# Queries of the second attention projected in three steps, and the padding of its values written earlier

## The chip, the cores and the metric

One program runs on all 8 cores of one Trainium2 chip. The metric is device microseconds of the slowest core; a lower number is better. Each core has TensorE (PE, matrix products, with PEld for its weight loads), VectorE (DVE), ScalarE (ACT), GpSimd (POOL) and SyncE (SP, which only issues DMAs here). Each engine works through its own list of instructions in order; semaphores order work between engines.

## The reference

Two post-norm transformer layers over four sequences of 512 tokens of width 256, in float32:

```python
x = layernorm(x + attn0(x))      # 32 query heads, 8 key heads of 64, rotary, causal
x = layernorm(x + ffn0(x))       # Hadamard-mixed gated MLP, 1024 wide
x = layernorm(x + attn1(x))      # 16 heads of 16, causal
x = layernorm(x + ffn1(x))       # 8 experts, top 2, and a shared MLP

# attn1
q, k, v = split(x @ w_attn, 3)               # 16 heads of 16 each
att = softmax(where(causal, q @ k.T / 4, -inf))
y = (att @ v) @ w_proj
```

The change touches the third line's queries and values only.

## The kernel before

Two cores share a sequence. Up to the first feed-forward layer each works out what it needs of all 512 tokens. In the second attention each core has keys and values of all 512 tokens (four tiles of 128, `TT`), but queries of its own 256 tokens only (`TO`, in two strips, `OWN`). Every float32 product is made from rounded parts: a matrix and its rest after rounding, in three products (`BY_WEIGHT`, `TERMS`), so a 256-wide contraction takes six matmuls.

The 16 heads of 16 columns are padded to 32 rows each, so four heads (`HPG`) make a group of 128 rows, and there are four groups (`G1`). Keys and queries come out of TensorE turned: a group on partitions, tokens along the row, 256 tokens of a group in half a PSUM bank (512 floats). Two groups make a pair.

The order of the work is written out by hand, engine by engine. Around the change it is this.

- GpSimd, end of the first feed-forward layer (line 1147 on): for each half of the tokens it takes the reciprocal root for the layer norm (`root`, recorded at line 218), waits until VectorE has chosen the core's own rows (`own_dve`), and then subtracts one step of expert weights (`rest_w2`, line 1130). In the second attention it first writes zeros into the padded columns of the values `v` (line 1452, semaphore `padded`), then spreads the queries into one copy per head with the other heads' rows zeroed (`single`, line 1457): four instructions for the four heads of group 0, then one for group 1; groups 2 and 3 follow behind a step of expert weights.
- TensorE (line 1216 on): it turns the second half of the tokens and the core's own rows, then projects the keys of pair 0 (`project_keys`, line 892), the queries of pair 0 (`project_queries(0)`, twelve matmuls, line 1231), and the values (line 899). Then the scores of head 0 and head 1 (`score`, line 1249, four matmuls a head), the queries of pair 1, and the loop over heads: scores two heads ahead, transposes of the probabilities (line 1262), products with the values (line 1284).
- ScalarE (line 1331 on): two copies of turned rows, then a wait for `padded`, the first half of the values (`take_values(0)`, line 1345), the rounding of the keys of pair 0 (`round_keys`, line 905), the first part of the queries of pair 0 (`round_queries`, line 1340), the other half of the values, and the exponentials (line 1352).
- VectorE (line 1388 on): the rests of the turned rows, the rest of the keys (`rest_keys`, line 911), the join of the query pair (`join_queries`, line 1399), the maxima of the scores (line 1406).

The eight PSUM banks are shared out in turn. Bank 0 holds the turned own rows, then the queries of pair 0, and then strip 0 of the scores of even heads. Bank 1 holds the turned second half of the tokens, and then strip 1 of the scores of even heads. Bank 6 holds the keys of pair 0 (second half of the tokens), then the queries of pair 1.

Of the kernel before, what the change touches and what calls it, by code (L numbers as in the profile page):

```python
# [7 lines left out]
ALU = mybir.AluOpType  # L8
# [72 lines left out]
def build(nc, x_rows, x_cols, w_qkv0, w_o0, w_ug, w_dp, ws_dp, cols_ffn, w_qk1, w_v1, w_o1, w_router, w_experts,  # L81
          c_ident, c_had, c_rope, c_mask, c_own_mask, c_own, c_experts, c_rest, c_heads, out):
    with ExitStack() as ctx:
        def sem(name):
            return ctx.enter_context(nc.semaphore(name))

        def sb(name, shape, dt=F32, at=ctx):
            return at.enter_context(nc.sbuf_tensor(name, shape, dt))
# [831 lines left out]
        with ExitStack() as room:  # L920
            w2_late = [sb(f"w2_late{n}", [P, W2_LATE, D], F32R, room) for n in range(2)]
            w2_raw = sb("w2_raw", [P, W2_RING, W2_STEP, D], at=room)
        sb("hidden_room", [P, 2, MT, T])
        normed1 = sem("a1_normed")
        product_ready0, out_done0, normed0 = sem("f0_product_ready"), sem("f0_out_done"), sem("f0_normed")
        new_turned, new_rounded, new_ready = sem("new_turned"), sem("new_rounded"), sem("new_ready")
# [2 lines left out]
        def first_ffn():  # L929
# [197 lines left out]
            def gpsimd(pool):  # L1127
                def rest_w2(n):
                    pool.wait_ge(w2_rounded, n + 1)
                    pool.tensor_tensor(w2_of(1, n), w2_room(n), w2_of(0, n).bitcast(F32), ALU.subtract).then_inc(w2_split, 1)  # L1130

                for u in range(MT):
                    pool.wait_ge(rounded, u + 1)
                    pool.tensor_tensor(hidden[1][:, u, :], product[:, u % 2, :], hidden[0][:, u, :].bitcast(F32),
                                       ALU.subtract).then_inc(hidden_ready, 1)
                    if u == 2:
                        pool.wait_ge(a1_rounded, 1)
                        pool.tensor_tensor(w_a1[1][:], a1_raw[:], w_a1[0][:].bitcast(F32),  # L1138
                                           ALU.subtract).then_inc(a1_split, 1)
                    if u == 3:  # L1140
                        pool.wait_ge(a1_rounded, 2)
                        pool.tensor_tensor(w_router2[1][:], router_raw[:], w_router2[0][:].bitcast(F32),
                                           ALU.subtract).then_inc(a1_split, 1)
                rest_w2(0)
                rest_w2(1)
                for n in range(2):
                    root(pool, n, var_ready, rstd_ready)
                    pool.wait_ge(own_dve, 4 + 2 * n)
                    rest_w2(2 + n)

            return sync, tensor, scalar, vector, gpsimd

        def second_attention():
            def tmp(name, shape, dt=F32):
                return sb(f"a1_{name}", shape, dt)
# [11 lines left out]
            def probs_t(h, lo, hi):  # L1167
# [2 lines left out]

            signed = tmp("signed", [P, G1, TO], F32R)
            q_s = tmp("q_s", [P, G1, TO])
            v = tmp("v", [P, TT, H1, ROWS1])
            AHEAD, SPREAD_AFTER = 3, (7, 11, 14)
            WIDEN_BEFORE = [1, 3, 4]
            probs = raw_room[:, 0:AHEAD * PROBS1].rearrange("p (n k) -> p n k", n=AHEAD)
# [3 lines left out]
            o_t = x_all[:].rearrange("p t d -> p (t d)").rearrange("p (g t) -> p g t", g=G1)  # L1180

            s_bank, t_bank, pv_bank, misc = bank[0:4], bank[4:6], bank[6], bank[7]
            own_turned, own_rounded, own_ready, v_ready, padded = (
                asem(n) for n in ("own_turned", "own_rounded", "own_ready", "v_ready", "padded"))
            queries_done, q_rounded, q_ready, q_joined = (
                asem(n) for n in ("queries_done", "q_rounded", "q_ready", "q_joined"))
            scored, maxed, exped, inverted = (asem(n) for n in ("scored", "maxed", "exped", "inverted"))
# [5 lines left out]
                asem(n) for n in ("out_done", "sums", "stats_done", "var_ready", "rstd_ready"))  # L1193
            out_bank = (s_bank[1], s_bank[0])
            x_bank, xo_bank = bank[1], bank[0]
            query_bank = (xo_bank, key_bank[1][0])

            def wide_rinv(g):
                return signed[:, g, :].bitcast(F32)
# [16 lines left out]
            def tensor(pe):  # L1216
# [6 lines left out]
                                          x_own[:, s, kc * P:(kc + 1) * P], ident[:])  # L1223
                mm.then_inc(own_turned, 1)

                def project_queries(pair):
                    for g in (2 * pair, 2 * pair + 1):
                        for s, m, kc in terms_by_weight:
                            if m and kc == 0:
                                pe.wait_ge(own_ready, 1)  # L1230
                            mm = pe.matmul(by_group(query_bank[pair])[:, g % 2, :], w_query(s, kc, g), xo_t[m][:, kc, :],
                                           start=(s, m, kc) == terms_by_weight[0], stop=(s, m, kc) == terms_by_weight[-1])
                    mm.then_inc(queries_done, 1)

# [1 line left out]
                project_keys(pe, 1, 0, (new_ready, 2))  # L1236
                pe.wait_ge(own_ready, 1)
                project_queries(0)
                project_values(pe, 1)

                def score(h):
                    g = h // HPG
                    pe.wait_ge(q_ready, h + 1 if g == 0 else HPG + g)
                    pe.wait_ge(k_ready, PAIRS + g // 2 + 1)
                    for s in range(OWN):
                        after(pe, exped, (h - 2) * OWN + s + 1)
                        dst = s_bank[(h % 2) * OWN + s]
                        for m in range(2):
                            mm = pe.matmul(dst[:, 0:KEYS[s]], q_t[:, h, s * P:(s + 1) * P], k_t[m][:, g, 0:KEYS[s]],  # L1249
                                           start=(m == 0), stop=(m == 1))  # L1250
                        mm.then_inc(scored, 1)
# [23 lines left out]
                def pv(g, tiles=range(TT)):  # L1275
                    if tiles[0] == 0:
                        for c in range(2):
                            pe.wait_ge(taken[c], HPG * (g + 1))
                        if g == 0:
                            pe.wait_ge(q_joined, PAIRS)  # L1280
                        after(pe, o_ready, g)
                    for kt in tiles:
                        for j in range(HPG):
                            mm = pe.matmul(pv_bank[j * ROWS1:(j + 1) * ROWS1, FIRST_OWN[kt] * P:TO], v[:, kt, g * HPG + j, :],  # L1284
                                           probs_t(g * HPG + j, TURN1_AT[kt], TURN1_AT[kt] + (OWN - FIRST_OWN[kt]) * P),
                                           start=(kt == 0), stop=(kt == TT - 1))
                    if kt == TT - 1:
                        mm.then_inc(pv_done, 1)
# [1 line left out]
                score(0)  # L1290
                score(1)
                pe.wait_ge(k_ready, PAIRS + 1)
                project_queries(1)
                for h in range(H1 - 1):
                    if h + 2 < H1:
                        score(h + 2)
# [34 lines left out]
            def scalar(act):  # L1331
# [2 lines left out]
                act.wait_ge(own_turned, 1)  # L1334
                act.copy(xo_t[0][:].rearrange("p k t -> p (k t)"), xo_bank[:]).then_inc(own_rounded, 1)

                def round_queries(pair):

                    act.wait_ge(queries_done, pair + 1)
                    act.activation(signed[:, 2 * pair:2 * pair + 2, :], by_group(query_bank[pair]), ACT.Copy,  # L1340
                                   scale=rest_rows[:, 1:2]).then_inc(q_rounded, 1)

                def take_values(n):
# [25 lines left out]
                take_values(0)  # L1369
                round_keys(act, 1, 0)  # L1370
                round_queries(0)
                take_values(1)

                act.wait_ge(w2_split, W2_EARLY)
                exp(0)
                for h in range(H1):
                    if h + 1 < H1:
                        exp(h + 1)
                    if h == 0:
                        round_queries(1)  # L1380
                    take_turned(h)
                    if h == 1:
                        round_keys(act, 1, 1)
                    if h in SPREAD_AFTER:
                        take_spread(h // HPG - 1)
                take_spread(G1 - 1)

            def vector(dve):
# [5 lines left out]
                                  xo_t[0][:].rearrange("p k t -> p (k t)").bitcast(F32), ALU.subtract).then_inc(own_ready, 1)  # L1394
                rest_keys(dve, 0, 1)

                def join_queries(pair):
                    dve.wait_ge(q_rounded, pair + 1)
                    dve.scalar_tensor_tensor(q_s[:, 2 * pair:2 * pair + 2, :], by_group(query_bank[pair]), rest_rows[:, 0:1],
                                             signed[:, 2 * pair:2 * pair + 2, :].bitcast(F32), ALU.mult, ALU.add).then_inc(q_joined, 1)  # L1400

                def maxima(h):
                    for s in range(OWN):
# [21 lines left out]

                rest_keys(dve, 1, 0)
                join_queries(0)
                dve.wait_ge(own_mask_in, 16)
                maxima(0)
                maxima(1)  # L1430
                for h in range(H1):
                    if h + 2 < H1:
                        maxima(h + 2)
                    if h == 0:
                        join_queries(1)
                    if h == 2:
                        rest_keys(dve, 1, 1)
                    if h % HPG == HPG - 1:
                        invert(h // HPG)
                    take_turned(h)  # L1440
                    if h in SPREAD_AFTER:
                        take_pv(h // HPG - 1)
# [6 lines left out]
                norm_rows(dve, 0, x_own, add, sums, 0, stats_done, var_ready, rstd_ready, normed1)  # L1449

            def gpsimd(pool):
                pool.memset(v[:, :, :, D1:], 0.0).then_inc(padded, 1)

                def single(g, j, n):

                    pool.wait_ge(q_joined, g // 2 + 1)
                    pool.tensor_tensor(q_t[:, g * HPG + j:g * HPG + j + n, :],
                                       q_s[:, g, :].rearrange("p (o t) -> p o t", o=1).to_broadcast([P, n, TO]),
                                       head_rows[:, j:j + n].rearrange("p (h o) -> p h o", o=1).to_broadcast([P, n, TO]),
                                       ALU.mult).then_inc(q_ready, 1)  # L1460
# [377 lines left out]
```

## Time and profile before

| what | value |
|---|---|
| median of 3 runs | 348.3 us (348.11 to 348.63) |
| the profiled execution | 347.76 us |
| its span on the slowest core (core 7) | 345.9 us |
| time around the span | 347.76 - 345.9 = 1.86 us |
| spans of the other cores | 344.5 to 345.7 us |
| granted TensorE clock, mean of a core | 0.990 to 0.994 of full speed |

The span runs from the first to the last instruction of a core. All times of rows are microseconds from its start, on core 7. Ends of matmuls are modelled, and spans of GpSimd are rough. PE counts as busy from the first to the last of a row of overlapping matmuls, so a run of twelve ends later than its twelfth starts.

### The profile page before, as it was taken

The page shows a single profiled execution, that of the slowest core. Times are in us where ns is not written, and L with a number is a line of the kernel's source. Part 1 is how long each engine was busy: PE and PEld are TensorE (multiplying, and loading weights), DVE is VectorE, ACT ScalarE, POOL GpSimd, SP SyncE. Part 2 cuts the span into 40 slices and gives each one's busy share as a digit, 9 for nine tenths or more (in the row PEclk, how much of TensorE's full clock was granted, in tenths as well). Part 3 has the DMA queues.
Part 4 walks back from the last instruction along what each step waited for, and adds up shares of the span by engine and source line. Part 5 has one row for each costly group of instructions (what it writes and reads, how often), then busy time and mean ns, then how long its engine had stood idle before and what let it go on. Part 6 is the DMA issues. An engine that isn't in the chain of part 4 may idle for free.

```text
span 345.9 us, 6946 instructions; the slowest of 8 cores (344.5 to 345.9 us)
## 1 busy us (share of the span) xinstructions
PE 329.2 (95%) x2253; PEld 271.5 (78%) x2253; DVE 236.6 (68%) x734; ACT 213.3 (62%) x555; POOL 166.4 (48%) x210
## 2 busy tenths in 40 slices
PE   7979999999999999999999999999999899999993
PEld 2759878797887969779697878877998867758992
DVE  2578889798897988989854015764266687743984
ACT  3256978879788897878955300574434698912430
POOL 0634245268576576756130150049854996411431
PEclk9978999999999999999999999999999999999999
DMA  6369310011010010100000000401263023000000
GB/s 171 117 176 291 145 47 15 18 49 30 2 31 3 0 32 1 33 0 2 33 1 2 1 2 0 153 0 37 86 199 121 4 72 112 2 0 2 2 2 30
DMA packets 6515, 17.51 MB, mean 51 GB/s; under 512 B 1488, under 2 KB 2128, under 8 KB 6096
## 3 DMA queue, kind: packets, MB, share of 16 engines
q1 hardware_dynamic: 6480, 17.07, 16.1%
q8 instruction: 19, 0.31, 0.4%
q14 instruction: 16, 0.13, 0.1%
HBM read 16.81 MB, written 0.26 MB: 49 GB/s over the span
## 4 chain that ended last, share of the span: by engine, by line
PE 80%; DVE 6%; POOL 6%; issue 3%; ACT 3%; DMA 2%; POOLq 0%; DVEq 0%; ACTq 0%
PE bank L358 13%; PE bank L394 11%; PE bank L374 10%; PE bank L323 9%; PE bank L407 8%; PE bank L1569 5%; PE bank L1249 4%; PE bank L1262 3%; PE bank L991 3%; PE bank L346 3%; PE bank L383 2%; PE bank L1019 2%; PE bank L1284 2%; POOL w_a L1138 2%; DMA a_o_t<-in_x_cols 2%
## 5 line engine op out<-in xcount | busy, mean ns | idle before, releaser
L528 ACT ACTIVATE a_probs<-bank,a_nmax 128x256 f32<-128x256 f32 (+3 forms) x128 | 66.7, 528 | 13.1 <-DVE a_nmax L626 10.7
L626 DVE CUSTOM_DVE_ANT_0 bank<-bank,mask_rows 128x256 f32<-128x256 f32 (+3 forms) x128 | 60.9, 509 | 11.4 <-PE bank L358 11.2
L358 PE MATMUL bank<-a_k_t,a_q_t 128*128 128x256 f32 (+2 forms) x256 | 62.7, 353 | 2.2 <-ACT a_probs L528 1.2
L536 ACT COPY a_probs_t<-bank 128x512 f32<-128x512 f32 x64 | 36.5, 587 | 25.3 <-PE bank L374 24.9
L374 PE MATMUL bank<-ident,a_probs 128*128 128x128 f32 x320 | 50.0, 276 | 0.0
L745 POOL TENSOR_TENSOR a_qk<-a_q_cos,a_q_sin 128x320 f32<-128x320 f32 x32 | 27.9, 873 | 39.9 <-DVE a_q_sin L617 39.6
L358 PEld LDWEIGHTS bank<-a_k_t,a_q_t 128*128 128x128 f32 x256 | 39.5, 194 | 5.0 <-issue 2.7
L374 PEld LDWEIGHTS bank<-ident,a_probs 128*128 128x128 f32 x320 | 39.2, 142 | 4.9 <-ACT a_probs L528 1.3
L323 PE MATMUL bank<-a_w_qkv,x_t 128*128 128x384 f32 x192 | 40.5, 350 | 0.4 <-issue 0.4
L394 PE MATMUL bank<-a_probs_t,a_v 128*64 128x512 f32 (+3 forms) x256 | 38.0, 439 | 0.7 <-ACT a_spread L540 0.7
L323 PEld LDWEIGHTS bank<-a_w_qkv,x_t 128*128 128x128 f32 x192 | 33.3, 193 | 1.9 <-issue 0.7
L394 PEld LDWEIGHTS bank<-a_probs_t,a_v 128*64 128x64 f32 x256 | 17.1, 136 | 21.2 <-issue 18.8
L407 PE MATMUL bank<-a_w_out,a_o_t 128*128 128x256 f32 x128 | 29.1, 381 | 0.0
L407 PEld LDWEIGHTS bank<-a_w_out,a_o_t 128*128 128x128 f32 x128 | 23.8, 190 | 3.3 <-issue 0.3
L528 ACT ACTIVATION_READ_ACCUMULATOR a_probs<-bank,a_nmax 128x1 f32 x128 | 25.8, 202 | 0.0
L991 PE MATMUL bank<-x_t,ug 128*128 128x512 f32 (+1 forms) x120 | 23.8, 353 | 1.0 <-DVE down L1104 1.0
L991 PEld LDWEIGHTS bank<-x_t,ug 128*128 128x128 f32 x120 | 19.4, 188 | 5.1 <-issue 1.6
L656 DVE TENSOR_TENSOR a_q_t<-bank,a_q_t 64x512 fp32r<-64x512 f32 x32 | 22.1, 689 | 1.0
L640 DVE COPY a_probs_t<-bank 128x256 f32<-128x256 f32 x32 | 13.5, 421 | 13.3 <-PE bank L374 13.3
L615 DVE TENSOR_TENSOR a_q_cos<-bank,a_rope 128x320 f32<-128x320 f32 x32 | 15.7, 492 | 8.6 <-PE bank L323 7.3
L1406 DVE CUSTOM_DVE_ANT_0 bank<-bank,mask_rows 128x256 f32<-128x256 f32 (+1 forms) x32 | 17.6, 573 | 4.5 <-PE bank L1249 4.4
L1352 ACT ACTIVATE raw_room<-bank,a_nmax 128x256 f32<-128x256 f32 (+1 forms) x32 | 18.7, 603 | 2.1 <-DVE a_nmax L1406 2.1
(174 smaller groups left out, 646.4 us busy)
## 6 DMA issues: line engine op xcount, KB each, us to landing
a_w_raw<-in_w_qkv SPq DMA_DIRECT2D x8, 384.0 KB, 5.8
w_raw<-in_w_experts SPq DMA_DIRECT2D x5, 512.0 KB, 3.4
a_ug_raw<-in_w_ug SPq DMA_DIRECT2D x8, 256.0 KB, 3.0
a_w_out<-in_w_o SPq DMA_DIRECT2D x1, 2048.0 KB, 15.1
raw_room<-in_w_experts SPq DMA_DIRECT2D x4, 512.0 KB, 4.6
down<-in_w_dp SPq DMA_DIRECT2D x1, 1024.0 KB, 8.1
raw_room<-in_w_qk SPq DMA_DIRECT2D x1, 1024.0 KB, 6.1
a_o_t<-in_x_cols SPq DMA_DIRECT2D x1, 512.0 KB, 5.4
```

What stands on the lines that cost most here:

```text
L323: mm = pe.matmul(project_bank(i, t)[:, 0:COLS], x_t[s][:, kc, t * P:(t + 1) * P], w_qkv[m][:, i % RING, kc, :], start=(s, m, kc) == (*TERM ...
L358: mm = pe.matmul(s_bank[c][:, col:col + wide], q_t[:, h, t * P:(t + 1) * P], k_t[m][:, 0:wide], start=(m == 0 and (t, col) == tiles[0]), s ...
L374: mm = pe.transpose(t_bank[c][:, col + (t - kt) * P:col + (t - kt + 1) * P], probs[:, h % 2, PROB_AT[t] + kt * P:PROB_AT[t] + (kt + 1) * P ...
L394: mm = pe.matmul(pv_bank[at:at + DH, kt * P:T], v[:, kt, :], probs_t[:, h, TURN_AT[kt]:TURN_AT[kt] + (TT - kt) * P], start=(kt == 0), stop ...
L407: mm = pe.matmul(out_bank[t][:, 0:D], o_t[:, k, t * P:(t + 1) * P], w_out[:, k, :], start=(k == 0), stop=(k == OUT_CHUNKS - 1))
L528: e = act.activation(probs[:, h % 2, PROB_AT[t]:PROB_AT[t] + w], s_bank[c][:, col:col + w], ACT.Exp, bias=nmax[:, h % 2, s:s + 1], scale=- ...
L536: act.copy(probs_t[:, h, 512 * c:512 * (c + 1)], t_bank[c][:]).then_inc(taken[c], 1)
L626: m = dve.tensor_tensor_reduce(at, at, mask_rows[:, T - (t + 1) * P:], -1.0, -MASKED, ALU.add, ALU.min, nmax[:, h % 2, s:s + 1])
L656: dve.tensor_tensor(q_t[DH:2 * DH, h, :], qk_bank[n][DH * j:DH * j + DH, :], q_t[0:DH, h, :].bitcast(F32), ALU.subtract).then_inc(q_t_read ...
L745: pool.tensor_tensor(qk[:, t, 0:QK, :].rearrange("p h d -> p (h d)"), q_cos[:, t % 2, :], q_sin[:, t % 2, :], ALU.add)
L991: mm = pe.matmul(dst[u % 2][:, lo:hi], ug[s][:, kc, at], x_t[m][:, kc, lo:hi], start=(s, m, kc) == terms[0], stop=(s, m, kc) == terms[-1])
L1352: act.activation(probs[:, h % AHEAD, PROB1_AT[s]:PROB1_AT[s] + KEYS[s]], s_bank[(h % 2) * OWN + s][:, 0:KEYS[s]], ACT.Exp, bias=nmax[:, h ...
```

## The change

- The queries are projected in three steps in place of two: group 0, group 1, groups 2 and 3. Group 1 moves from the second half of bank 0 into bank 1. Each step has its own rounding on ScalarE and its own join on VectorE; the first two are 256 wide in place of one of 512.
- The copies of group 0 wait for the join of group 0 alone. The scores of head 0, which write banks 0 and 1, wait for the joins of groups 0 and 1.
- The zeros of the values' padding are written by GpSimd in the first feed-forward layer, behind `rest_w2(2)` and ahead of the second `root`. The values get a tile of their own for that.

```diff
@@ first_ffn, gpsimd
                     pool.wait_ge(own_dve, 4 + 2 * n)
                     rest_w2(2 + n)
+                    if n == 0:
+                        pool.memset(a1_v[:, :, :, D1:], 0.0).then_inc(padded, 1)
@@ second_attention
-            query_bank = (xo_bank, key_bank[1][0])
+            query_bank = (xo_bank, x_bank, key_bank[1][0])
+
+            QUERY_GROUPS = ((0,), (1,), (2, 3))
@@ tensor
-                def project_queries(pair):
-                    for g in (2 * pair, 2 * pair + 1):
+                def project_queries(n):
+                    for g in QUERY_GROUPS[n]:
...
                 project_queries(0)
+                project_queries(1)
                 project_values(pe, 1)
...
                     pe.wait_ge(k_ready, PAIRS + g // 2 + 1)
+                    if h == 0:
+                        pe.wait_ge(q_joined, 2)
@@ scalar
                 round_queries(0)
+                round_queries(1)
                 take_values(1)
@@ vector
                 join_queries(0)
+                join_queries(1)
                 dve.wait_ge(own_mask_in, 16)
@@ gpsimd
-                pool.memset(v[:, :, :, D1:], 0.0).then_inc(padded, 1)
-
                 def single(g, j, n):
 
-                    pool.wait_ge(q_joined, g // 2 + 1)
+                    pool.wait_ge(q_joined, min(g + 1, len(QUERY_GROUPS)))
```

What was `project_queries(1)`, `round_queries(1)` and `join_queries(1)` for groups 2 and 3 becomes step 2, at the same places of the lists.

## Rows read from the trace of the kernel before

**Rows 1.** The page: TensorE's busy time, and its granted clock in 40 slices.

```profile
PE 329.2 (95%) x2253; PEld 271.5 (78%) x2253; DVE 236.6 (68%) x734; ACT 213.3 (62%) x555; POOL 166.4 (48%) x210
...
PEclk9978999999999999999999999999999999999999
```

**Rows 2.** The chain of waits, 255 to 273 us: start, length, what.

```profile
256.52 2.40 POOL w_early L1130
...
260.00 0.71 POOL rstd L218
...
262.46 2.38 POOL w_early L1130
264.84 0.90 POOL a_v L1452
...
266.36 0.51 ACT ug L905
...
266.89 0.69 DVE ug L911
267.58 0.67 DVE a_q_s L1399
...
268.32 0.62 POOL ug L1457
...
268.99 1.67 PE bank L1249 x8
```

**Rows 3.** The timeline, 262 to 276 us: start, length, engine, line, idle before.

```profile
262.86 1.92 PE L892 MATMUL bank<-x_t,w_a 128*128 128x256 f32 x12
...
264.62 1.52 PE L1231 MATMUL bank<-xo_t,w_a 128*128 128x256 f32 x12
264.78 0.96 POOL L1452 MEMSET a_v<- 128x1024 f32 x1
...
265.77 0.59 ACT L1345 COPY a_v<-bank 128x512 f32<-128x512 f32 x1 [2.05 <-POOL a_v L1452]
...
265.98 1.52 PE L899 MATMUL bank<-w_a,x_t 128*128 128x256 f32 x12
266.25 0.61 ACT L905 ACTIVATE ug<-bank 128x512 fp32r<-128x512 f32 x1
266.74 0.69 ACT L1340 ACTIVATE a_signed<-bank,rest_rows 128x512 fp32r<-128x512 f32 x1
...
267.50 0.74 DVE L1399 SCALAR_TENSOR_TENSOR a_q_s<-bank,rest_rows,a_signed 128x512 f32<-128x512 f32 x1
...
268.32 4.18 POOL L1457 TENSOR_TENSOR ug<-a_q_s,head_rows 128x256 fp32r<-128x256 f32 x5 [2.58 <-DVE a_q_s L1399]
...
268.99 1.67 PE L1249 MATMUL bank<-ug 128*128 128x256 f32 x8 [1.49 <-POOL ug L1457]
```

**Rows 4.** Busy time of each engine from 269 to 307 us.

```profile
269.00:307.00 38.00, 37.89 (x334) 28.49 (x335) 26.76 (x90) 29.14 (x86) 25.64 (x20) 1.00 0.14 43
```

**Rows 5.** The timeline around the second root, 244 to 262 us.

```profile
258.96 0.43 DVE L145 BATCH_NORM_STATS2 stats<-x_all 128x6 f32<-128x256 f32 x1
...
259.75 0.17 DVE L151 TENSOR_SCALAR var<-moments 128x2 f32<-128x2 f32 x1
...
260.00 0.70 POOL L218 TENSOR_TENSOR rstd<-var,half 128x2 f32<-128x2 f32 x1 [1.08 <-DVE var L151]
```

**Rows 6.** Groups by shape, 262 to 312 us: one operation at two widths.

```profile
L1406 DVE CUSTOM_DVE_ANT_0 bank<-bank,mask_rows 128x512 f32<-128x512 f32 x16 | 11.4, 716 | 0.0
L1352 ACT ACTIVATE raw_room<-bank,a_nmax 128x512 f32<-128x512 f32 x16 | 11.3, 708 | 0.0
...
L1352 ACT ACTIVATE raw_room<-bank,a_nmax 128x256 f32<-128x256 f32 x16 | 8.0, 498 | 2.1 <-DVE a_nmax L1406 2.1
...
L1406 DVE CUSTOM_DVE_ANT_0 bank<-bank,mask_rows 128x256 f32<-128x256 f32 x16 | 6.9, 430 | 4.4 <-PE bank L1249 4.4
```

**Rows 7.** DMA issues of the whole span: size, median us to landing.

```profile
w_raw<-in_w_experts SPq DMA_DIRECT2D x5, 512.0 KB, 3.4
```

More of the change, by code:

```diff
@@ L923, in build @@
         sb("hidden_room", [P, 2, MT, T])
+        a1_v = sb("a1_v", [P, TT, H1, ROWS1])
+        padded = sem("a1_padded")
         normed1 = sem("a1_normed")
@@ L1172, in second_attention @@
             q_s = tmp("q_s", [P, G1, TO])
-            v = tmp("v", [P, TT, H1, ROWS1])
+            v = a1_v
             AHEAD, SPREAD_AFTER = 3, (7, 11, 14)
@@ L1182, in second_attention @@
             s_bank, t_bank, pv_bank, misc = bank[0:4], bank[4:6], bank[6], bank[7]
-            own_turned, own_rounded, own_ready, v_ready, padded = (
-                asem(n) for n in ("own_turned", "own_rounded", "own_ready", "v_ready", "padded"))
+            own_turned, own_rounded, own_ready, v_ready = (
+                asem(n) for n in ("own_turned", "own_rounded", "own_ready", "v_ready"))
             queries_done, q_rounded, q_ready, q_joined = (
@@ L1195, in second_attention, with of_groups @@
             x_bank, xo_bank = bank[1], bank[0]
-            query_bank = (xo_bank, key_bank[1][0])
+            query_bank = (xo_bank, x_bank, key_bank[1][0])
+            QUERY_GROUPS = ((0,), (1,), (2, 3))
+            def of_groups(n):
+                return slice(QUERY_GROUPS[n][0], QUERY_GROUPS[n][-1] + 1), slice(0, TO)
             def wide_rinv(g):
@@ L1230, in project_queries @@
                                 pe.wait_ge(own_ready, 1)
-                            mm = pe.matmul(by_group(query_bank[pair])[:, g % 2, :], w_query(s, kc, g), xo_t[m][:, kc, :],
+                            mm = pe.matmul(by_group(query_bank[n])[:, g - QUERY_GROUPS[n][0], :], w_query(s, kc, g), xo_t[m][:, kc, :],
                                            start=(s, m, kc) == terms_by_weight[0], stop=(s, m, kc) == terms_by_weight[-1])
@@ L1279, in pv @@
                         if g == 0:
-                            pe.wait_ge(q_joined, PAIRS)
+                            pe.wait_ge(q_joined, len(QUERY_GROUPS))
                         after(pe, o_ready, g)
@@ L1292, in tensor @@
                 pe.wait_ge(k_ready, PAIRS + 1)
-                project_queries(1)
+                project_queries(2)
                 for h in range(H1 - 1):
@@ L1335, in scalar, with round_queries @@
                 act.copy(xo_t[0][:].rearrange("p k t -> p (k t)"), xo_bank[:]).then_inc(own_rounded, 1)
-                def round_queries(pair):
-                    act.wait_ge(queries_done, pair + 1)
-                    act.activation(signed[:, 2 * pair:2 * pair + 2, :], by_group(query_bank[pair]), ACT.Copy,
+                def round_queries(n):
+                    act.wait_ge(queries_done, n + 1)
+                    act.activation(signed[:, *of_groups(n)], by_group(query_bank[n])[:, 0:len(QUERY_GROUPS[n])], ACT.Copy,
                                    scale=rest_rows[:, 1:2]).then_inc(q_rounded, 1)
@@ L1379, in scalar @@
                     if h == 0:
-                        round_queries(1)
+                        round_queries(2)
                     take_turned(h)
@@ L1395, in vector, with join_queries @@
                 rest_keys(dve, 0, 1)
[L1397 to L1400, printed above, removed]
+                def join_queries(n):
+                    dve.wait_ge(q_rounded, n + 1)
+                    dve.scalar_tensor_tensor(q_s[:, *of_groups(n)], by_group(query_bank[n])[:, 0:len(QUERY_GROUPS[n])], rest_rows[:, 0:1],
+                                             signed[:, *of_groups(n)].bitcast(F32), ALU.mult, ALU.add).then_inc(q_joined, 1)
                 def maxima(h):
@@ L1434, in vector @@
                     if h == 0:
-                        join_queries(1)
+                        join_queries(2)
                     if h == 2:
```

## Prediction

> **What bounds the kernel now.** I read the page first: TensorE is busy 95% of the span, and its clock is granted almost everywhere [rows 1], so time is to be won only where TensorE stands still. The change lies where the first feed-forward layer ends and the second attention begins, so next came the chain of waits there [rows 2]. The reader is to see that it does not run over TensorE at all between 256.5 and 269.0 us: GpSimd (the root, the weight rest), then GpSimd's zeros, ScalarE's copy of the values, ScalarE's rounding of the keys, VectorE's rest of the keys, VectorE's join of the queries, GpSimd's first copy of a head, and only then the first score at 268.99. The zeros are on this chain although nobody needs them yet: ScalarE's list has the copy of the values behind them and the rounding of the keys behind that.
>
> The timeline of the same stretch shows what stands idle [rows 3]. TensorE had the keys of pair 0 done at 262.86 + 1.92 = 264.78, the queries at 264.62 + 1.52 = 266.14, the values at 265.98 + 1.52 = 267.50, and then waited 1.49 us for GpSimd's copy. ScalarE took the keys up at 266.25, 1.47 us after they were there. From 269 to 307 us TensorE is busy 37.89 of 38.00 us, at a granted clock of 1.00 [rows 4]: once the scores have begun, TensorE is the bound up to the output product. So an earlier first score should move everything behind it by as much.
>
> **The padding moved.** Taken away: zeros of 0.96 us [rows 3] and their hand-over. ScalarE had stood idle for 2.05 us when it took up the first half of the values at 265.77, and it was the zeros that ended the wait [rows 3]; so it was free at 263.72, the values having been projected before, and `take_values(0)` of 0.59 now runs at about 263.75 to 264.35, beside TensorE's keys. The keys' rounding then starts when the keys are there: 264.78 + 0.05 = 264.83 in place of 266.25, and ends 0.61 later at 265.44. The rest of the keys runs 0.03 later for 0.69 (both as between these two in [rows 2, 3]): 265.47 to 266.16.
>
> Put in: the same zeros behind `rest_w2(2)`, which ends at 256.52 + 2.40 = 258.92 [rows 2]. In the old place they started 0.06 before the reported end of such a step (264.84 against 264.78 [rows 2, 3]), so I put them at 258.86 to 259.82. Behind them in GpSimd's list waits the second root, which stands on the chain, and for which VectorE's normalisation waits, and all behind it. Its variance comes at 259.75 + 0.17 = 259.92 and it began at 260.00, after 1.08 us of idleness [rows 5]. So the zeros fit with 0.18 us to spare, and cost nothing. If that cover is not enough, every microsecond above it is on the chain. Bounds of the zeros in the new place: 0.96 as measured, and 2.40, the subtraction of as many elements by the same engine [rows 2]; the latter would put the root off by 258.86 + 2.40 - 260.00 = 1.26 us. I take 0.96, since it is the same instruction. No DMA hangs on the move: the expert weights' semaphore still follows `rest_w2`.
>
> **Queries in two steps.** Twelve matmuls take 265.98 - 264.62 = 1.36 us from start to start [rows 3], so six take 0.68, and TensorE's total is unchanged. Group 0 ends 0.68 before group 1, at 265.46; group 1 at 266.14 as before. Widths of 256 do not occur in these two instructions, so I price them by the nearest ones: ScalarE 708 to 498 ns and VectorE 716 to 430 ns from 512 to 256 columns [rows 6], so 0.69 - 0.21 = 0.48 for the rounding and 0.74 - 0.29 = 0.45 for the join. The other bound is no saving at all, 0.69 and 0.74.
>
> - Group 0: rounding at 265.46 + 0.05 = 265.51 (ScalarE is free at 265.44) to 265.99. Join: VectorE still has the keys' rest; in [rows 2, 3] the join began 0.08 before that one's end, so 266.08 to 266.53. From the join's start plus length to GpSimd's copy is 0.08 there, and from the copy's start to the first score 0.67 [rows 2, 3]: copy at 266.61, score possible at 267.28.
> - Group 1: rounding at 266.14 + 0.05 = 266.19 to 266.67, join 0.07 later (267.50 against 266.74 + 0.69 [rows 3]) at 266.74 to 267.19, and the new wait in front of the scores of head 0 is met at about 267.24. Behind that wait stands all of TensorE's list, so it counts in full; it is met just ahead of the other.
> - TensorE itself: the values started at 265.98 and take 1.36 from start to start, so the next matmul may start at 267.34.
>
> The three lie within 0.10 us of each other; the last is TensorE's own, at 267.34. With hand-overs not resolved better than some hundredths I take 267.4 for the first score: 268.99 - 267.4 = 1.6 us.
>
> Later needs are met with the same distance as now: the five copies of heads took 4.18 us [rows 3], and now start at 266.61, 1.71 earlier; group 1's copy, the fifth, finds its join done at 267.19. The second half of the values is taken at 267.5 as before, ahead of the first exponential, which itself waits for a maximum at 268 or later. The expert weights that GpSimd rounds next were ordered far ahead (3.4 us to landing [rows 7]) and later ones follow GpSimd's own progress. So no clock time other than TensorE's is left to hold the loop where it was.
>
> A rule speaks against cutting instructions up. The Trainium skill (VectorE: DVE Perf Modes, Rules for kernel authors) says to keep the number of operations small. The rows agree that halves cost more than half [rows 6]: two roundings 0.96 against 0.69 and two joins 0.90 against 0.74, 0.43 us together. Charged to the path, this would leave 1.6 - 0.43 = 1.2 us; by the timeline the second halves run beside TensorE's values, where both engines have nothing else, and the sum stays 1.6.
>
> **The sum.** Profiled execution 347.76 - 1.6 = 346.2 us (span 345.9 - 1.6 = 344.3). The median stood 0.54 above it, at 348.3; less 1.6 that is **346.7 us**.
>
> **The rivals.**
>
> - Halves at full price. Rounding of group 0 265.51 to 266.20, join 266.27 to 267.01, copy at 267.09, score 267.76; group 1's join ends at 267.7 too. Gain 1.2, time 347.1. For it: only other operations show the slope. Against it: both engines show it [rows 6].
> - GpSimd and VectorE get in each other's way at the new place. There the zeros lie beside VectorE's add, statistics and variance; in the old place VectorE stood idle for most of them. If the zeros had to wait for three instructions of about 0.43 each, as the statistics take [rows 5], they would end 1.2 us later and the root would be put off by about 1.1. Gain 0.5, time 347.8. The Trainium skill (SBUF — State Buffer, Who interferes with whom) has such a lock between the two engines, for VectorE's two-port modes; of the instructions there only the variance, a tensor-scalar, is of a kind it names, which alone would be 0.07 us late. No row here shows an overlap of that kind. Against it: the weight rests of GpSimd read and write far more than the zeros and still took 2.38 to 2.40 on both sides of the normalisation [rows 2].
> - The shift is lost on the way: a wait in the loop or at the layer's end that does not hang on the first score takes up the idleness. Gain 0, time 348.3. Against it: TensorE's 0.11 us of idleness over 38 us [rows 4] leaves no room for such a wait now; an engine second in line would have to be nearly as late, and ScalarE is busy 29.14 of 38.
> - Slower: the zeros hold up the root for longer than the scores gain. It is one place, GpSimd's list between 258.9 and 260.0. It decides from zeros that take 0.96 + 0.18 + 1.6 = 2.7 us there. At 3.5 the time would be 349.1. Against it: even the subtraction of as many elements takes 2.40.
>
> **Chances and range.** Forecast (gain 1.3 to 1.7) 0.66; halves at full price 0.08; lock 0.11; shift lost 0.09; slower 0.06. What a measurement of this kernel can tell from no change is 0.2%, 0.7 us. Faster by more: the first two and half of the lock, 0.80; within: the other half and the lost shift, 0.14; slower 0.06. The gain is at most 1.65 (TensorE's own list), and runs scatter by 0.3 below the median, so the range begins at 346.3; it ends at 347.6, where the gain falls under 0.7, leaving out 0.2 at most.
>
> **What would show it.** Right: zeros at about 258.9 and the root still at 260.0; ScalarE's keys at about 264.8; two joins of about 0.45; TensorE's idleness before the first score at most 0.1 us; the first score at about 267.4, and the stretch of a busy TensorE behind it [rows 4] as long as before, so that the span is 1.6 shorter. Wrong: a root after 260.1, joins near 0.74, or a first score at 267.4 with an end that has not moved.

## Result, and the profile after

| | before | after |
|---|---|---|
| median | 348.21 us (347.94 to 348.63, 4 runs) | 345.91 us (345.69 to 346.24, 4 runs) |
| profiled execution | 347.76 us | 345.71 us |
| slowest span | 345.9 us (core 7) | 343.9 us (core 1) |

The ratio after to before is 0.9944, with a 95% interval of 0.993 to 0.9959: 1.95 us faster (1.43 to 2.44). The forecast was 346.7 us in a range of 346.3 to 347.6, so the time fell below the range by 0.4 us, although the forecast gain of 1.6 us lies inside the interval. The medians themselves differ by 2.30 us. Single executions of 350 us and more, with the cores of a die at a lower granted clock, came up in several kernels below; the ratios leave them out.

The chain of waits after, on core 1 (start, length, what; "issue" is time in which the profile shows no wait), answers to [rows 2]:

```profile
256.19 2.40 POOL w_early L1132
258.59 0.89 POOL a_v L1153
259.48 0.15 issue
...
259.68 0.71 POOL rstd L218
...
262.11 0.66 PE bank L1231 x4
262.76 1.69 PE bank L892 x12
264.45 1.36 PE bank L1240 x12
265.82 1.36 PE bank L899 x12
267.18 1.46 PE bank L1261 x8
```

The reader is to see two things. From 262.11 on, the chain runs over TensorE alone: keys, queries, values, scores, each where the last one ended. The other engines have left it. And the zeros stand on the chain between the weight rest and the root only in form: behind them GpSimd still has 0.15 us before the root can be issued.

The timeline of the same core gives the steps one by one (start, length, engine, line; idle before and its releaser in brackets), and answers to [rows 3] and [rows 5]:

```profile
258.53 0.95 POOL L1153 MEMSET a_v<- 128x1024 f32 x1
...
259.43 0.17 DVE L151 TENSOR_SCALAR var<-moments 128x2 f32<-128x2 f32 x1
...
259.68 0.70 POOL L218 TENSOR_TENSOR rstd<-var,half 128x2 f32<-128x2 f32 x1 [0.19 <-DVE var L151]
...
263.28 0.59 ACT L1357 COPY a_v<-bank 128x512 f32<-128x512 f32 x1
...
264.49 0.60 ACT L905 ACTIVATE ug<-bank 128x512 fp32r<-128x512 f32 x1 [0.62 <-PE bank L892]
265.12 0.69 DVE L911 SCALAR_TENSOR_TENSOR ug<-bank,ug 128x512 fp32r<-128x512 f32 x1 [0.42 <-ACT ug L905]
265.17 0.47 ACT L1352 ACTIVATE a_signed<-bank,rest_rows 128x256 fp32r<-128x256 f32 x1
265.54 1.44 PEld L899 LDWEIGHTS bank<-w_a,x_t 128*128 128x128 f32 x12
265.65 1.53 PE L899 MATMUL bank<-w_a,x_t 128*128 128x256 f32 x12
265.73 0.47 DVE L1412 SCALAR_TENSOR_TENSOR a_q_s<-bank,rest_rows,a_signed 128x256 f32<-128x256 f32 x1
265.85 0.47 ACT L1352 ACTIVATE a_signed<-bank,rest_rows 128x256 fp32r<-128x256 f32 x1 [0.21 <-PE bank L1240]
266.29 4.18 POOL L1469 TENSOR_TENSOR ug<-a_q_s,head_rows 128x256 fp32r<-128x256 f32 x5 [1.77 <-DVE a_q_s L1412]
266.36 0.48 DVE L1412 SCALAR_TENSOR_TENSOR a_q_s<-bank,rest_rows,a_signed 128x256 f32<-128x256 f32 x1 [0.16 <-ACT a_signed L1352]
266.96 1.24 PEld L1261 LDWEIGHTS bank<-ug 128*128 128x128 f32 x8
267.01 1.62 PE L1261 MATMUL bank<-ug 128*128 128x256 f32 x8
```

To compare times of two executions they are best counted from one event ahead of the edit: the start of the second variance (line 151), 259.75 before [rows 5] and 259.43 after. The first score then came 268.99 - 259.75 = 9.24 us behind it before, and 267.01 - 259.43 = 7.58 after: 1.66 us earlier. The row of the scores has no bracket any more; TensorE waits for nothing there. Behind the first score nothing is given back. From 267 to 305 us TensorE is as busy as it was [rows 4], in the columns of that view:

```profile
267.00:305.00 38.00, 37.90 (x336) 28.39 (x335) 26.88 (x90) 29.61 (x87) 25.61 (x20) 1.00 0.15 47
```

From the first score to the store at the end it is 74.48 us on this core, against 74.52 on core 7 before. So of the span's 2.0 us the edit accounts for 1.66 and the time ahead of the variance for 0.32. Nothing of the edit runs ahead of the variance but the zeros, and they do not move it: from the first variance to the second it is 5.92 to 5.94 us on every core of every kernel here. What the 0.32 are, the experiments had to tell.

### The profile page after: what moved, and what is told of

Its sections match the earlier page's. It is cut to its first block, busy times and chain, and to the rows that moved or that the text cites. A ratio compares the mean times of both kernels' runs of the same rounds, so it can differ in the third digit from the quotient of the medians.

```text
span 343.9 us, 6948 instructions; the slowest of 8 cores (341.4 to 343.9 us)
## 1 busy us (share of the span) xinstructions
PE 329.1 (96%) x2253; PEld 270.8 (79%) x2253; DVE 236.9 (69%) x735; ACT 213.8 (62%) x556; POOL 166.5 (48%) x210
## 4 chain that ended last, share of the span: by engine, by line
PE 83%; DVE 6%; POOL 5%; issue 3%; ACT 2%; POOLq 0%; DVEq 0%; ACTq 0%
PE bank L358 12%; PE bank L394 11%; PE bank L374 10%; PE bank L323 9%; PE bank L407 8%; PE bank L1581 5%; PE bank L1261 4%; PE bank L1274 3%; PE bank L993 3%; PE bank L346 3%; PE bank L135 2%; PE bank L383 2%; PE bank L1021 2%; PE bank L1296 2%; POOL w_a L1140 2%
## 5 line engine op out<-in xcount | busy, mean ns | idle before, releaser
L323 PE MATMUL bank<-a_w_qkv,x_t 128*128 128x384 f32 x192 | 39.8, 346 | 0.9 <-issue 0.9
L756 POOL COPY a_wide_rinv<-a_rinv 128x256 f32<-128x256 f32 x16 | 6.3, 397 | 27.3 <-DVE a_rinv L634 27.3
```

What stands on the lines that cost most here:

```text
L323: mm = pe.matmul(project_bank(i, t)[:, 0:COLS], x_t[s][:, kc, t * P:(t + 1) * P], w_qkv[m][:, i % RING, kc, :], start=(s, m, kc) == (*TERM ...
```

## Experiments

In the table, "to score" is the time from the second variance to the first score, over the eight cores of the profiled execution; "ahead" is the mean over cores of the second variance's start. The edit is told in the sections below.

| kernel | to score, us | ahead, us | slowest span | median | ratio to before |
|---|---|---|---|---|---|
| before | 9.23 to 9.25 | 259.0 | 345.9 | 348.21 | |
| changed | 7.57 to 7.82 | 258.4 | 343.9 | 345.91 | 0.9944 |
| again | 7.57 to 7.71 | 258.1 | 343.7 | 345.86 | 0.995 (0.9936 to 0.9963) |
| pad_only | 8.63 to 8.71 | 258.2 | 346.1 | 347.22 | 0.9982 (0.9969 to 0.9994) |
| split_only | 8.96 to 8.99 | 258.1 | 345.2 | 347.38 | 0.9992 (0.9982 to 1.0001) |
| pad_twice | 8.37 to 8.52 | 258.2 | 345.1 | 346.95 (one run) | |
| bank7 | 7.58 to 8.12 | 258.2 | 343.8 | 345.60 (one run) | |
| warm | 7.58 to 7.71 | 257.3 | 342.3 | 344.04 | 0.9895 (0.9881 to 0.9909) |
| warm_before | 9.23 to 9.25 | 257.2 | 344.3 | 346.03 | 0.995 (0.9933 to 0.9968) |
| warm_both | 7.57 to 7.71 | 257.0 | 342.3 | 344.12 | 0.9899 (0.9883 to 0.9915) |
| warm_without | 9.23 to 9.25 | 257.0 | 344.2 | 345.85 | 0.9946 (0.9932 to 0.996) |

Ratios compare with the kernel before on the same chip. Its median was 347.91 us on the chip of again, pad_only, split_only and warm, 347.31 on that of pad_twice, bank7 and warm_before, and 347.92 on that of warm_both and warm_without. warm_both and warm_without are the kernels of warm and warm_before once more.

**The changed kernel again, in more rounds.** No edit.

> The changed kernel once more, in five rounds. Theory A (the edit is worth 1.66 us on every core, from the second variance to the first score 9.24 us before and 7.58 after; what the median moved beyond that came from how long the slowest core's first attention ran at half the clock, 6.83 us in the profile of before and 3.41 in that of after): first score again 7.58 us behind the second variance, and the ratio to before nearer 0.995 (1.7 us) than the 0.9934 of the first medians. Rival B (the edit also shortens the part ahead of it): the first 35 us hold at most one stretch of 3.41 us at half clock on every core, and the gain stays at 2.0 to 2.3 us.

Measured: ratio 0.995, 1.74 us; 7.57 to 7.71 us to the score. That is theory A's number, but the run does not decide. The interval (1.3 to 2.2 us) holds rival B's 2.0, the medians differ by 2.05 us, and no core of the profiled execution had more than one stretch of 3.4 us at half the clock, as rival B has it; three cores had none. The decision comes from the kernels compared without the falls of the clock, further down. The kernel before, on this chip, had a median of 347.91 us over 20 runs, 0.4 below the 348.3 on which the forecast was built.

**Each half of the edit by itself.** pad_only is the kernel before with

```diff
                     rest_w2(2 + n)
+                    if n == 0:
+                        pool.memset(a1_v[:, :, :, D1:], 0.0).then_inc(padded, 1)
...
             def gpsimd(pool):
-                pool.memset(v[:, :, :, D1:], 0.0).then_inc(padded, 1)
```

and split_only is the changed kernel with these lines the other way round.

> The kernel before with the zeros moved and nothing else. Theory A, by the same row-by-row sum: the keys are rounded 1.4 us earlier, but the query pair's last matmul still ends at 266.14, so rounding 266.18 to 266.87, join 266.92 to 267.66, copy 267.75, first score 268.42 in place of 268.99; gain 0.57 us, 8.67 us from the second variance to the first score. Rival C (the two edits are worth their own lengths, and add): the zeros' 0.96 us are gained in full, 8.3 us.

> The changed kernel with the zeros written where they were. Theory A: ScalarE still rounds the keys at 266.25, so group 0 is rounded 266.74 to 267.21 and joined 267.50 to 267.97, copy at 268.06, first score at 268.73; gain 0.26 us, 8.98 us from the second variance to the first score. With the padding alone (0.57) that makes 0.83, half of the 1.66 of both together. Rival C: 0.70 us, the difference of 1.66 and 0.96, so 8.55 us.

Measured 8.64 us to the score on most cores for the padding (expected 8.67; gain 0.60) and 8.97 for the split (expected 8.98; gain 0.27). Rival C, that each part is worth its own length, is out: it asked for 8.3 and 8.55. The halves add up to 0.87 us and together give 1.66. The rows say why. First pad_only, core 2:

```profile
265.38 0.60 ACT L905 ACTIVATE ug<-bank 128x512 fp32r<-128x512 f32 x1 [0.60 <-PE bank L892]
...
266.75 0.69 ACT L1344 ACTIVATE a_signed<-bank,rest_rows 128x512 fp32r<-128x512 f32 x1 [0.77 <-PE bank L1235]
267.47 0.75 DVE L1403 SCALAR_TENSOR_TENSOR a_q_s<-bank,rest_rows,a_signed 128x512 f32<-128x512 f32 x1 [0.76 <-ACT a_signed L1344]
...
268.96 1.43 PE L1253 MATMUL bank<-ug 128*128 128x256 f32 x7 [0.90 <-POOL ug L1459]
```

The keys come early, but then ScalarE stands 0.77 us waiting for the last of twelve query matmuls, and VectorE 0.76 behind it. Then split_only, core 4:

```profile
265.29 0.59 ACT L1355 COPY a_v<-bank 128x512 f32<-128x512 f32 x1 [2.06 <-POOL a_v L1464]
...
265.77 0.60 ACT L905 ACTIVATE ug<-bank 128x512 fp32r<-128x512 f32 x1
266.26 0.84 ACT L1350 ACTIVATE a_signed<-bank,rest_rows 128x256 fp32r<-128x256 f32 x2
...
268.24 1.66 PE L1259 MATMUL bank<-ug 128*128 128x256 f32 x8 [1.09 <-POOL ug L1469]
```

ScalarE still waits 2.06 us for the zeros, and both query groups are there, at about 265.7, before it comes to them at 266.26: the split only shortens the last two links. Each half alone meets a wait that the other one removes. The medians are too coarse for these sizes: pad_only's interval just leaves out no change, split_only's does not.

**Where the rest of the time came from.** warm is the changed kernel, and warm_before the kernel before, with

```diff
                 for c in (2, 0, 1):
                     score(0, 0, c)
+                keep_clock(pe, pv_bank, 4)
...
                     score(i, 1, 2)
+                    if i == 0:
+                        keep_clock(pe, pv_bank, 3)
                     beside(0)
```

where `keep_clock`, a helper that the kernel has already, issues matmuls of zeros, here seven more, into a bank that is not in use there. The place was found by the granted clock. Busy times by stretch (after PE, PEld, DVE, ACT, POOL come the granted clock, the DMA share and GB/s), first core 7 of the kernel before, then core 1 of the changed one:

```profile
20.00:24.00 4.00, 2.33 (x9) 1.78 (x8) 3.85 (x14) 2.88 (x9) 1.04 (x1) 0.67 0.98 233
24.00:28.00 4.00, 4.00 (x15) 3.70 (x15) 1.71 (x6) 1.60 (x6) 1.93 (x3) 0.50 0.96 261
```

```profile
20.00:24.00 4.00, 1.86 (x11) 1.34 (x10) 3.83 (x13) 2.88 (x9) 0.74 (x1) 1.00 1.01 251
24.00:28.00 4.00, 4.00 (x17) 3.67 (x16) 2.07 (x10) 1.86 (x7) 2.24 (x3) 0.57 0.97 269
```

This is the first head of the first attention, the same instructions in both. TensorE has little to do from 20 to 24 us, and its clock then falls from 2.4 to 1.2 GHz: on core 7 before, for most of both stretches; on core 1 after, in the second alone, where 0.57 over 4 us makes 3.4 us at the lower level. Before, all eight cores had such a fall and cores 2 and 7 the longest (345.6 and 345.9 us, two of the three slowest spans). In the changed kernel's execution two cores had none, and they were 1.4 us or more faster than all others (341.4 and 341.6 us).

The same holds for all 56 cores of the seven profiled executions without these matmuls. The stretch at the lower level comes in three sizes, none, 3.4 and 6.8 us, and the second variance starts at 256.1 to 257.8 us on the 16 cores with none, at 258.0 to 259.5 on the 36 with 3.4, and at 259.5 to 260.3 on the 4 with 6.8.

> The changed kernel with seven more matmuls of zeros on TensorE in the first attention, four behind the scores of its first head and three behind the next score, where TensorE stood idle for 1.24 and 0.90 us at about 21 and 23 us. In the profile of after six cores ran 3.41 us at half the clock from about 24 us on, and two did not and had spans 2.0 us shorter or more. Theory A: if that idleness is what half the clock follows, all cores keep the full clock up to the last few us, mean clock 0.997, and the slowest span falls from 343.9 to about 341.7, the time to about 343.6. Rival D (the half clock there comes whatever TensorE does): clocks and spans stay as in the changed kernel, 345.9 us.

Measured: 344.04 us, ratio 0.9895. That is 0.4 above theory A's 343.6, as the slowest span stayed 0.6 above its 341.7. No core had a stretch at 1.2 GHz there any more. Core 4:

```profile
20.00:24.00 4.00, 3.40 (x17) 1.82 (x17) 3.75 (x11) 2.88 (x9) 0.65 (x1) 1.00 1.02 261
24.00:28.00 4.00, 4.00 (x29) 3.79 (x27) 3.40 (x15) 2.60 (x9) 2.34 (x3) 1.00 0.95 254
```

Rival D is out: the same 4 us, with TensorE kept at work for 3.40 of them, are followed by 29 matmuls at the full clock where 15 or 17 were begun before. Beside the changed kernel on the same chip (345.86 us) the seven matmuls are worth 1.82 us. All spans lie between 341.4 and 342.3 us. With the same seven matmuls the two kernels could be compared without this disturbance:

> The kernel before with the seven matmuls of zeros in the first attention and without the change. Theory A: all cores keep the full clock there, the slowest span falls to about 343.9 and the time to about 345.7; beside the changed kernel with the same seven (344.04 us, slowest span 342.3) the change is then worth 1.66 us, with 9.24 and 7.58 us from the second variance to the first score, and no stretch at half the clock early on either side. Rival B (the change shortens something else too): 2.0 us or more between the two.

> The changed kernel with the seven matmuls of zeros, beside the next run on one chip. Theory A: 1.66 us per core (7.58 against 9.24 us from the second variance to the first score), so the two medians differ by 1.7 us within some tenths, and the mean over cores of the second variance's time is the same in both. Rival B (the change also shortens the part ahead of it): medians 2.0 us or more apart, and the second variance earlier with the change.

> The kernel before with the seven matmuls of zeros, beside the run above. Theory A: 1.7 us slower than it, within some tenths. Rival B: 2.0 us or more.

Measured on one chip: 345.85 us (345.78 to 345.97) without the change, 344.12 (344.07 to 344.44) with it: 1.73 us. To the score it is 9.24 and 7.58 us, and ahead of it the means are 257.0 and 257.0. Rival B is out: ahead of the edit both kernels are alike. The seven matmuls took 1.82 us off the changed kernel. Off the kernel before they took 1.7 and 1.9 us by the ratios of two chips (0.995 and 0.9946), 1.28 and 2.07 by the medians. So the falls of the clock cost both kernels the same within some tenths; whether the change also shifts a little how often the clock falls is not shown. The 0.32 us between the two profiled executions lie within what the falls do: core 7 before had 6.8 us at the lower level and core 1 after 3.4, and cores with equal falls still differ by 0.8 to 1.7 us. The first pair, warm against warm_before on two chips, had stood 1.99 us apart, at the edge of rival B; its spans differ by 2.0, of which 0.31 is where the slowest core's second variance lay (258.09 and 257.78) while the means were 257.2 and 257.3.

**How much room the zeros have.** pad_twice is the changed kernel with a second write of 1024 zeros a partition, into the columns that the values fill later:

```diff
                         pool.memset(a1_v[:, :, :, D1:], 0.0).then_inc(padded, 1)
+                        pool.memset(a1_v[:, :, :, 0:D1], 0.0).then_inc(padded, 1)
```

> The changed kernel with a second write of zeros of the same size (into the columns that the values fill later) right behind the first. Theory A: the root is ready 0.19 us behind the zeros, so a second 0.89 us puts it off by 0.70; the root begins 0.95 us behind the second variance in place of 0.25, and the first score 8.28 behind it in place of 7.58. Rival E (VectorE and GpSimd get in each other's way there): the second write takes longer than 0.96, or VectorE's statistics and variance beside it are stretched. Rival F (the zeros are hidden with more room than the rows show): 7.58.

Measured: the root starts 1.05 to 1.07 us behind the second variance in place of 0.25, and the first score 8.37 to 8.41 us behind it on six cores, 0.79 to 0.83 later than with one write. (The other two, 8.51 and 8.52, have the slower matmuls of the last section.) So the room is as small as forecast, rival F is out, and what goes beyond it is paid in full. But the size is 0.1 above theory A's 0.70, and the timeline shows rival E at work, in a place of its own (core 2):

```profile
258.94 0.95 POOL L1153 MEMSET a_v<- 128x1024 f32 x1
259.05 0.43 DVE L145 BATCH_NORM_STATS2 stats<-x_all 128x6 f32<-128x256 f32 x1
...
259.39 0.41 DVE L149 BATCH_NORM_AGGREGATE moments<-stats 128x2 f32<-128x6 f32 x2
259.83 0.95 POOL L1154 MEMSET a_v<- 128x1024 f32 x1
259.84 0.97 DVE L151 TENSOR_SCALAR var<-moments 128x2 f32<-128x2 f32 x1
259.93 0.88 DVE L911 SCALAR_TENSOR_TENSOR ug<-bank,ug 128x512 fp32r<-128x512 f32 x1
...
260.89 0.70 POOL L218 TENSOR_TENSOR rstd<-var,half 128x2 f32<-128x2 f32 x1
```

The variance, two elements a partition, takes 0.17 us in every other place; here it began 0.01 us behind the second write and took 0.97, up to 0.03 us behind that write's end. The keys' rest behind it ended with it, after 0.88 us in place of 0.69. The root waited for the variance, and that is the 0.1 us that theory A had not. The statistics and the aggregates beside the first write have their usual 0.43 and 0.41. The Trainium skill (SBUF — State Buffer, Who interferes with whom) has a rule of this kind: VectorE's copies, casts and tensor-scalars in a two-port mode share a port pair with GpSimd, and whichever comes second waits for the whole of the other's instruction. By that rule the variance waits for the write, and the trace agrees: 0.97 against 0.17 us. That the variance ran in such a mode no row shows. In the changed kernel the variance began at 259.43 and the zeros ended at 259.48, and its row is 0.17 long. The 0.05 us in which the two rows overlap are about the 0.06 by which the second write here began before the first one's reported end. So the change just escapes this.

**The added wait.** bank7 is the changed kernel with group 1 in a bank that head 0's scores do not touch:

```diff
-            query_bank = (xo_bank, x_bank, key_bank[1][0])
+            query_bank = (xo_bank, key_bank[1][1], key_bank[1][0])
...
-                    if h == 0:
-                        pe.wait_ge(q_joined, 2)
...
                     if h == 1:
+                        pe.wait_ge(q_joined, 2)
                         project_keys(pe, 1, 1)
```

> The changed kernel with group 1 of the queries in bank 7 in place of bank 1, so that the scores of head 0 need not wait for its join (the keys of the second pair, which use bank 7 later, wait for it instead). Theory A: the values' matmuls were back to back with the first score already, so 7.58 us stays. Rival G (the wait for the second join holds TensorE): the first score comes up to 0.1 us earlier.

Measured: 7.58 to 7.59 us on four cores; the others lie at 7.71 to 7.74 and one at 8.12. The wait does not make these: this kernel has none, and single cores of the changed kernel lie as high with it (last section). The wait for the second join costs nothing; rival G is out.

## Why the prediction was right and where it failed

**The padding.** Right. The zeros took 0.95 us at 258.53, as put 0.06 before the weight rest's reported end, and the root kept its 0.25 us behind the variance in every kernel with one write. The idleness before it is 0.19 us where 0.18 was worked out. The keys were rounded at 264.49, which is 5.06 us behind the variance; forecast 264.83 - 259.75 = 5.08.

**The split.** Right. Roundings of 256 columns took 0.47 us and joins 0.47 and 0.48 (forecast 0.48 and 0.45). Halves cost more than half, 0.94 against 0.69 and 0.95 against 0.74. The Trainium skill (VectorE: DVE Perf Modes, Rules for kernel authors) advises keeping the number of VectorE's operations small, and the rows agree that two cost more than one. Charged to the path, the extra 0.25 and 0.21 us would have left a gain of 1.2; they ran beside the values' matmuls and cost nothing. GpSimd's copy came 6.86 us behind the variance (forecast 6.86), the first score 7.58, which is TensorE's own limit of 267.34 - 259.75 = 7.59.

**The shift.** Right: 74.48 us from the first score to the store, 74.52 before.

**The sum.** Here it failed. It took the profiled execution, 347.76, less the gain of 1.6, and added 0.54 for the step from the profiled execution to the median. The 346.7 lay 0.79 us above the measured 345.91, and three differences make that up. The gain is the smallest: 267.34 was rounded up to 267.4, which put it at 1.6 where the cores show 1.66; that is 0.06. The median after stood 0.20 above its profiled execution (345.91 - 345.71) and not 0.54; that is 0.34. And the two profiled executions lie 2.05 apart, 0.39 more than the edit's 1.66, of which 0.32 lie ahead of the edit. So the step that failed is the one from a profiled execution to the time of a kernel, with the term "runs scatter by 0.3 below the median" that ended the range at 346.3.

What the runs showed in its place is that this scatter is not noise about one value. For the greater part it is how long the slowest of eight cores runs its first attention at 1.2 GHz. With the seven matmuls the kernel before took 345.78 to 345.97 us; on the same chip without them eight of its nine executions took 347.14 to 348.27. With them on both sides the change is worth 1.73 us, 0.07 from the 1.66 of the rows. Two signs were shown and not asked: the table of before gives clocks of 0.990 to 0.994 (0.990 on cores 2 and 7, and core 7 is the slowest), and the clock's row of the page has its only digits under 9 in the third and fourth slice [rows 1].

A better base alone would not have met the time. Beside the result the kernel before stood at 348.21; less 1.66 that is 346.55. From its medians on the later chips, 347.31 to 347.92, it is 345.65 to 346.26. How the 0.64 us between 346.55 and 345.91 divide between falls of the clock and chance is open.

**The rivals.** Halves at full price: out, by the 0.47 us. The shift lost: out. The zeros in VectorE's way: out for one write, as neither the zeros (0.95 us) nor the variance moved. pad_twice shows an overlap that does cost, but the other way round from what the forecast feared: the variance waits for the zeros, not the zeros for the statistics.

## What to carry to other kernels

When a handed-on chain has a late start and a late link, price the two cures together and alone by the same row-by-row sum: here 0.60 and 0.27 us alone, 1.66 together. A chain that ends in the bound engine's own queue gave a gain that rows fixed to within some hundredths here, counted from an event ahead of the edit; the median over eight cores needed the clock's rows as well. And idle TensorE time that costs nothing where it lies can cost behind it: seven matmuls of zeros took about 1.8 us off the kernel with and without the change, and the changed kernel with them has the lowest medians here, 344.04 and 344.12 us.

## What was not expected of the hardware

- Gaps of 1.24 and 0.90 us on TensorE at about 21 and 23 us (the second 0.42 on the four cores whose clock had fallen by then) came with 3.4 or 6.8 us at 1.2 GHz on 40 of 56 profiled cores, and on the other 16 with none; with the seven matmuls in these gaps the granted clock stayed at 1.00 there on all 32 cores of four profiled executions. Why some cores escape is open.
- A tensor-scalar of two elements a partition on VectorE took 0.97 us beside a write of zeros on GpSimd, 0.17 otherwise.
- With the other engines off the chain, small delays of single cores show up in the time to the score. The 7.82 us of core 4 in the changed kernel come from expert weights that landed late and held up ScalarE, as its row there says, and with it the first keys' rest, behind which VectorE normalises:

```profile
257.84 1.05 ACT L1062 CAST w_early<-raw_room 128x1024 fp32r<-128x1024 f32 x1 [1.93 <-DMA raw_room<-in_w_experts]
```

The 8.12 us of core 4 in bank7 have the same row with 2.22 us of waiting. On core 7 of the changed kernel (7.70 us) the chain has twelve matmuls of queries and of values at 1.41 us each where core 1 has 1.36, at the same granted clock of 1.00. Kernels without the change have such cores too, but there the chain over the other engines hides it: on core 6 of warm_before TensorE waits 1.37 us before the first score in place of 1.49 to 1.51, and the score comes no later. Why these matmuls are slower is open:

```profile
263.73 1.41 PE bank L1240 x12
265.14 1.41 PE bank L899 x12
```
